# Denominators by chunk, small steps off VectorE, and written-out orders for the first and last five pairs

### What is the reference?

```python
def xattn(x, kv_cache, wq, wk, wv, wo):
    q, k_new, v_new = x @ wq.T, x @ wk.T, x @ wv.T
    k, v = concat([kv_cache, k_new], 1), concat([kv_cache, v_new], 1)
    return softmax(q @ k.T / sqrt(256)) @ v @ wo.T
def attn(x):                       # 16 heads of 16
    q, c = x @ W_q.T, x @ W_dkv.T  # c: 64 wide
    k, v = c @ W_uk.T, c @ W_uv.T
    return (softmax(causal(q @ k.T) / 4) @ v) @ W_o_w.T + W_o_b
def qlinear(x, w):
    ws = mean(abs(w)) + EPS;            wq = clip(round(w / ws), -1, 1)
    xs = max(abs(x), -1) / 127 + EPS;   xq = clip(round(x / xs), -128, 127)
    return (xq @ wq.T) * xs * ws
def ffn(x):
    return qlinear(silu(qlinear(x, w_gate)) * qlinear(x, w_up), w_down)
x = x + xattn(layernorm(x), ctx_2048, wq, wk, wv, wo)
x = x + attn(layernorm(x))
x = x + ffn(layernorm(x))
```

### What does the change do?

The denominators of the latent attention are taken in two chunks of 64 columns in place of one of 128. Four small steps leave VectorE: the addition of EPS to the variance (to GpSimd), the rounding of the normalised input of the MLP (to ScalarE), the gate's scale (to GpSimd), and the last addition (the scaling to ScalarE, the sum to GpSimd). PSUM banks are dealt out anew, and waits are written out at each call. The calls of the first and last five pairs are written out in an order of their own on all engines; six steps between them remain a loop, with another order and other lags. SyncE's loads wait for the last reader of their buffer, call by call, and stand in another order. The diff, cut to its core:

```diff
             def load_down(p):
-                if p == 0:
-                    sp.wait_ge(s["wquant01_made"], 2)
 ...
             def load_ctx0(p):
+                if p >= 2:
+                    sp.wait_ge(s["scores_mm0"], due(p - 2))
 ...
             def load_rows0(p):
+                if p >= 2:
+                    sp.wait_ge(s["values_mm0"], due(p - 2))
 ...
-            load_x_ln(0); load_consts(0); load_wqk(0); load_ctx0(0)
-            load_ctx1(0); load_wv(0); load_x_ln(1); load_rows0(0)
-            load_rows1(0); load_rows2(0); load_mixed(0); load_last(0)
-            load_x_res(0); load_ctx0(1); load_weights(0); load_ctx1(1)
-            load_x_ln(2); load_rows0(1); load_rows1(1); load_rows2(1)
-            load_mixed(1); load_gate_up(0); load_ctx0(2); load_ctx1(2)
 ...
+            load_ctx0(0); load_consts(0); load_wqk(0); load_x_ln(0)
+            load_gate_up(0); load_ctx1(0); load_x_ln(1); load_wv(0)
+            load_ctx0(1); load_ctx1(1); load_rows0(0); load_rows2(0)
+            load_rows1(0); load_x_ln(2); load_ctx1(2); load_last(0)
 ...
             def latent_values(p):
 ...
-                for t in range(2):
-                    for b in range(2):
-                        for j in range(4):
-                            mm = pe.matmul(pv_banks(b)[quarter(j), P:2 * P], one_block[half(b), HD * (1 - t):HD * (1 - t) + QUARTER],
-                                           prob_h[half(b), j, :, :, t, :].rearrange("p n c q -> p c n q"),
-                                           start=(t == 0), stop=(t == 1), skip_group_check=True)
+                for c in range(DC):
+                    for t in range(2):
+                        for b in range(2):
+                            for j in range(4):
+                                mm = pe.matmul(pv_banks(b)[quarter(j), P + c * HALF:P + (c + 1) * HALF],
+                                               one_block[half(b), HD * (1 - t):HD * (1 - t) + QUARTER], prob_h[half(b), j, :, c, t, :],
+                                               start=(t == 0), stop=(t == 1), skip_group_check=True)
 ...
             def sum_gate_up(p):
-                pe.wait_ge(s["rsum1_made"], due(p + 1))
-                if p == 0:
-                    pe.wait_ge(s["wabs01_made"], 1)
+                pe.wait_ge(s["exp_done"], due(p + 2))
 ...
             def step(t):           # TensorE, now for six steps only
-                up_0(t - 14)
-                keys(t - 9)
-                queries(t - 9)
-                down(t - 15)
 ...
-            for t in range(8, 31):
-                step(t)
+                scores1(t - 11)
+                values2(t - 12)
+                gather_max(t - 11)
 ...
+            turn_xn1(0); keys(0); queries(0); scores0(0)
+            scores1(0); gather_max(0); turn_xn1(1); new_values(0)
+            keys(1); queries(1); new_values(1); add_sums(0)
+            scores1(1); scores0(1); values2(0); values1(0)
 ...
+            values0(1); gather_max(2); turn_xn2(0); values3(1)
+            values1(1); turn_xn1(3); sum_gate_up(0); add_sums(2)
 ...
+            for t in range(16, 22):
                 step(t)
 ...
+            latent_keys_values(13); latent_out(12); values2(15); latent_scores(13)
+            values1(15); gather_latent_max(13); values3(15); values0(15)
+            turn_xq(12); turn_xn2(14); up_1(12); gate_1(12)
 ...
+            up_1(14); turn_xq(15); gate_0(15); gate_1(15)
+            up_1(15); turn_hq(14); up_0(15); down(14)
+            turn_hq(15); down(15)
 ...
             def norm_stats(n, p, src):      # VectorE
-                dve.wait_ge(s[f"mean_made{n}"], due(p))
-                dve.tensor_scalar(var_eps[n][:], mean_var[n][:, 1:2], EPS, None, ALU.add).then_inc(s[f"var_made{n}"], 1)
 ...
-                dve.tensor_scalar(xn3[:], xn3[:], rxs[:], MAGIC, ALU.mult, ALU.add).then_inc(s["xq_rounded"], 1)
 ...
-            def gate_scale(p):
-                dve.wait_ge(s["xq_made"], due(p))
-                dve.tensor_scalar(cg[:], xs[:], gscale_half[:], None, ALU.mult).then_inc(s["cg_made"], 1)
 ...
-            def mlp_add(p):
 ...
-                dve.scalar_tensor_tensor(out=y_sb[p % 2][:], in0=bank(1)[:, 0:D], scalar=sd[:], in1=x2[p % 2][:],
-                                         op0=ALU.mult, op1=ALU.add).then_inc(s["y_made"], 1)
 ...
+            def round_xn3(p):               # ScalarE
 ...
+            def scale_down_out(p):
+                act.wait_ge(s["down_mm"], due(p))
 ...
+                act.activation(y_sb[p % 2][:], bank(2)[:, 0:D], ACT.Copy, scale=sd[:]).then_inc(s["y_scaled"], 1)
 ...
+            def root(n, p):                 # GpSimd
+                pool.tensor_scalar(var_eps[n][:], mean_var[n][:, 1:2], EPS, None, ALU.add).then_inc(s[f"var_made{n}"], 1)
 ...
+            def gate_scale(p):
+                pool.wait_ge(s["rxs_made"], due(p))
+                pool.tensor_scalar(cg[:], xs[:], gscale_half[:], None, ALU.mult).then_inc(s["cg_made"], 1)
 ...
+            def mlp_add(p):
+                pool.wait_ge(s["y_scaled"], due(p))
+                pool.tensor_tensor(y_sb[p % 2][:], y_sb[p % 2][:], x2[p % 2][:], ALU.add).then_inc(s["y_made"], 1)
```

More of the change, by code:

```diff
@@ L293, in store @@
                 sp.dma_start(out_pair[p], y_sb[p % 2][:]).then_inc(s[f"y_out{p % 2}"], 16)
-            load_x_ln(0); load_consts(0); load_wqk(0); load_ctx0(0)
-            load_ctx1(0); load_wv(0); load_x_ln(1); load_rows0(0)
-            load_rows1(0); load_rows2(0); load_mixed(0); load_last(0)
-            load_x_res(0); load_ctx0(1); load_weights(0); load_ctx1(1)
-            load_x_ln(2); load_rows0(1); load_rows1(1); load_rows2(1)
-            load_mixed(1); load_gate_up(0); load_ctx0(2); load_ctx1(2)
[L301 to L309, removed]
+            load_ctx0(0); load_consts(0); load_wqk(0); load_x_ln(0)
+            load_gate_up(0); load_ctx1(0); load_x_ln(1); load_wv(0)
+            load_ctx0(1); load_ctx1(1); load_rows0(0); load_rows2(0)
+            load_rows1(0); load_x_ln(2); load_ctx1(2); load_last(0)
+            load_mixed(0); load_weights(0); load_ctx0(2); load_x_res(0)
+            load_rows0(1); load_x_ln(3); load_rows1(1); load_mixed(1)
+            load_rows2(1); load_last(1); load_rows1(2); load_ctx1(3)
+            load_x_ln(4); load_ctx0(3); load_x_res(1); load_rows0(2)
+            load_rows2(2); load_last(2); load_mixed(2); load_ctx0(4)
+            load_ctx1(4); load_rows0(3); load_x_res(2); load_down(0)
+            load_rows2(3); load_x_ln(5); load_rows1(3); load_mixed(3)
+            load_last(3); load_ctx0(5); load_x_res(3); load_ctx1(5)
+            load_rows2(4); load_mixed(4); load_x_ln(6); load_last(4)
+            load_x_res(4); load_rows1(4); load_rows0(4); load_rows2(5)
+            load_rows0(5); load_mixed(5); load_rows1(5)
+            for p in range(6, 10):
+                load_ctx0(p)
+                load_ctx1(p)
+                load_x_ln(p + 1)
+                load_last(p - 1)
+                load_x_res(p - 1)
+                store(p - 6)
                 load_rows0(p)
@@ L495, in latents @@
+                pe.wait_ge(s["xn2_t_made"], due(p))
+                if 12 <= p < 14:
+                    pe.wait_ge(s["y_scaled"], due(p - 3))
                 for d in range(DC):
@@ L506, in latent_keys_values @@
                 pe.wait_ge(s["ckv_made"], due(p))
+                if 3 <= p < 15:
+                    pe.wait_ge(s["hq_t_made"], due(p - 3))
+                if 2 <= p < 9:
+                    pe.wait_ge(s["gated1"], due(p - 2))
+                if p == 10:
+                    pe.wait_ge(s["gated1"], due(p - 2))
+                if p >= 12:
+                    pe.wait_ge(s["gated1"], due(p - 2))
+                pe.wait_ge(s["o1_made"], due(p + 1))
+                if p == 13:
+                    pe.wait_ge(s["hidden_made0"], due(p - 2))
                 for i in range(4):
-                    pe.matmul(bank(0)[quarter(i), 0:D], ckv_t[half(0), quarter(i)], w_ukv_sb[half(0), :],
+                    pe.matmul(bank(3)[quarter(i), 0:D], ckv_t[half(0), quarter(i)], w_ukv_sb[half(0), :],
                               start=True, stop=True, skip_group_check=True)
@@ L585, in gate_0 @@
             def gate_0(p):
-                pe.wait_ge(s["shifted1"], due(p + 1))
+                if p < 7:
+                    pe.wait_ge(s["o1_t_made"], due(p + 3))
+                if p == 8:
+                    pe.wait_ge(s["o1_t_made"], due(p + 3))
+                if p == 11:
+                    pe.wait_ge(s["o1_t_made"], due(p + 3))
+                if p >= 15:
+                    pe.wait_ge(s["xq_t_made"], due(p))
+                pe.wait_ge(s["shifted0"], due(p + 1))
                 mlp_in(bank(4), w_gate_q, 0, "gate_mm0")
@@ L590, in up_0 @@
             def up_0(p):
+                if p < 11:
+                    pe.wait_ge(s["k2_t_made"], due(p + 2))
+                if p >= 12:
+                    pe.wait_ge(s["k2_t_made"], due(p + 2))
```

(255 more changed lines are left out.)

528 lines of the change are left out of this document (326 added, 202 removed).

### Where does the old version spend its time?

The page is one execution under the profiler, slowest core; times in us unless marked ns, Lnnn a source line. Parts: engine busy times, 40 slices in busy tenths (PEclk is TensorE's granted clock), DMA queues, the critical chain, the costliest instruction groups (busy, mean ns, idle before and its releaser), DMA issues.

```text
span 497.1 us, 17710 instructions
## 1 busy us (share of the span) xinstructions
PE 427.4 (86%) x7812; PEld 286.4 (58%) x7812; DVE 340.4 (68%) x731; ACT 180.0 (36%) x443; POOL 166.9 (34%) x220
## 2 busy tenths in 40 slices
PE   4669099898999999989799999999999999959643
PEld 3244056484757575756657576858585857646321
DVE  0313154276787877868687878888887888987973
ACT  2111315050616162515335252626161616324321
POOL 2101071534261606043252525252525232452220
PEclk9977679999999999999999999999999999997777
DMA  8996939988878888767778796969596953000000
GB/s 295 380 381 226 392 96 386 366 297 314 299 267 297 279 281 292 260 222 241 264 255 307 246 327 212 354 220 366 197 352 213 363 202 119 12 13 3 13 11 21
DMA packets 49308, 119.81 MB, mean 241 GB/s; under 512 B 4560, under 2 KB 31696, under 8 KB 48848
## 3 DMA queue, kind: packets, MB, share of 16 engines
q1 hardware_dynamic: 49232, 118.69, 68.1%
HBM read 116.57 MB, written 2.10 MB: 239 GB/s over the span
## 4 chain that ended last, share of the span: by engine, by line
PE 72%; DMA 7%; SPq 7%; DVE 6%; issue 5%; ACT 1%; POOL 1%; DVEq 0%; POOLq 0%
PE PS L369 16%; PE PS L358 15%; PE PS L351 8%; PE PS L345 7%; PE PS L375 6%; DMA ctx_t_sb<-in_ctx_new 5%; PE PS L533 3%; DMA last_sb<-in_ctx_last 2%; PE PS L616 2%; PE PS L561 2%; PE PS L339 2%; PE PS L566 2%; SPq L236 2%; PE PS L609 2%; DVE o_t L798 1%
## 5 line engine op out<-in xcount | busy, mean ns | idle before, releaser
L358 PE MATMUL PS<-ctx_t_sb,q_t 128*32 128x417 f32 x1024 | 99.1, 535 | 6.7 <-DMA ctx_t_sb<-in_ctx_new 5.2
L193 POOL TENSOR_TENSOR k_heads<-k_t,consts_sb 128x512 f32<-128x512 f32 x32 | 32.6, 1039 | 129.6 <-ACT k_t L1025 129.6
L358 PEld LDWEIGHTS PS<-ctx_t_sb,q_t 128*32 128x32 f32 x1024 | 34.0, 113 | 64.0 <-issue 52.3
L998 ACT ACTIVATE prob<-PS,minus_max 128x417 f32<-128x417 f32 x64 | 38.0, 607 | 86.3 <-DVE minus_max L709 86.3
L1118 POOL TENSOR_TENSOR rstd<-var_eps,minus_half 128x1 f32<-128x1 f32 x48 | 28.3, 590 | 95.6 <-DVE var_eps L677 95.6
L369 PE MATMUL PS<-rows_sb,prob_t 128*32 128x256 f32 x1024 | 58.9, 380 | 0.0
L1061 ACT ACTIVATE hidden<-hidden,numbers 128x1024 f32<-128x1024 f32 x16 | 18.4, 1148 | 106.2 <-DVE numbers L874 106.2
L369 PEld LDWEIGHTS PS<-rows_sb,prob_t 128*32 128x32 f32 x1024 | 38.1, 110 | 13.2
L681 DVE STREAM_TRANSPOSE prob_t<-prob 128x640 f32<-128x640 f32 (+1 forms) x32 | 33.1, 1035 | 18.2 <-ACT prob L998 18.2
L1121 POOL TENSOR_SCALAR xn<-x,mean_var,rstd 128x256 f32<-128x256 f32 x32 | 39.7, 1246 | 0.3
L798 DVE RECIPROCAL o_t<-PS 128x256 f32<-128x256 f32 x16 | 28.1, 1757 | 11.3 <-PE PS L566 11.3
(11 more groups left out here) (133 smaller groups left out, 916.5 us busy)
## 6 DMA issues: line engine op xcount, KB each, us to landing
rows_sb<-in_ctx_rows SPq DMA_DIRECT2D x64, 512.0 KB, 7.2
ctx_t_sb<-in_ctx_old SPq DMA_DIRECT2D x32, 834.0 KB, 9.4
ctx_t_sb<-in_ctx_new SPq DMA_DIRECT2D x32, 770.0 KB, 10.8
rows_end_sb<-in_ctx_rows SPq DMA_DIRECT2D x32, 512.0 KB, 5.2
x_ln<-in_x SPq DMA_DIRECT2D x16, 128.0 KB, 11.1
mixed_sb<-in_ctx_tail SPq DMA_DIRECT2D x32, 64.0 KB, 4.9
last_sb<-in_ctx_last SPq DMA_DIRECT2D x32, 64.0 KB, 9.5
x_res<-in_x SPq DMA_DIRECT2D x16, 128.0 KB, 7.3
```

The source lines that it names most:

```text
L193: return eng.tensor_tensor(dst, src.rearrange("p (b k) -> p b k", b=2).unsqueeze(2).to_broadcast([P, 2, GH, HALF]), head_rows.unsqueeze(1) ...
L358: mm = pe.matmul(bank(i)[quarter(g), 0:SLOTS], q_t[:, d, quarter(i)], ctx_t_sb[p % 2][b][:, g, d, :], start=(d == 0), stop=(d == DC - 1))
L998: ins = act.activation(prob[:, i, 1:1 + SLOTS], bank(i)[:, 0:SLOTS], ACT.Exp, bias=minus_max[:, i:i + 1], scale=1.0 / D ** 0.5, accum_out= ...
```

### What were the times without the change?

| | before |
|---|---|
| median of three runs | 499.28 us (498.35 to 502.78) |
| profiled execution's own time, and its span | 498.87 us, 497.1 us |
| TensorE busy | 427.4 us (86%) |
| VectorE busy | 340.4 us (68%) |
| ScalarE busy | 180.0 us (36%) |
| GpSimd busy | 166.9 us (34%) |
| DMA | 119.81 MB, mean 241 GB/s |
| chain that ended last, by engine | PE 72%, DMA 7%, SPq 7%, DVE 6% |

### What was predicted before the run?

The prediction took TensorE to bound the middle and VectorE to be busy 11.74 of 13 us in the drain, with the gain at the ends: 499 - 15 (fill) - 12 (drain) + 3 (denominators) = 475 us, range 458 to 490.

### Faster or slower?

The edit cost 2.2% of the run time.

The changed kernel takes 511.34 us (median of four runs, 507.76 to 514.56), the kernel before 500.43 us on the same chip: a ratio of 1.0215 with a 95% interval of 1.0129 to 1.0300. The profiled execution after took 514.56 us, its span is 512.7 us (before 498.87 and 497.1). Runs over 1.5% above the fastest of their kernel are left out of the ratios; only one kernel, the one with its block edges moved, had any.

The account below looks back on a forecast made before the run.

Parts of the forecast that it names:

- the term for the denominators: Middle of the run: denominators in 64-column pieces double the matmuls of line 566, costing 3 us over sixteen pairs.
- A second step: Middle of the run: the sum 499 - 15 - 12 + 3 counts no loss there for the written-out orders.
- The fill: Start, to 87 us: early weight loads remove TensorE's hole, transfers stay near 390 GB/s; 15 us gained.
- The gain in the drain: After the last cross-attention values: better interleaving brings 63.7 us to about 52 us, 12 us gained.
- The way to the other side: Middle: long in-order lists stall engines on semaphores, about 2.5 us a pair, ending near 505 us; slower by over 1%: 0.06.

### Why was the prediction wrong?

**The main cause.** The forecast was 475 us, the measured time 511.34 us against 500.43 before. The denominators by chunk cost more than everything else in the change gained. With the denominators put back into one matmul and all else kept, the kernel took 490.86 us, 1.8% below the kernel before. With the denominators by chunk alone, put into the kernel before, it took 527.02 us, 5.4% above it.

**How they cost it.** The chunks double the matmuls of this call. In an undisturbed pair the call and the one ahead of it then take 1.48 us where one matmul for all columns takes 1.36, in the written-out order: 2 us over sixteen pairs. The rest is in gaps and in the clock behind them. TensorE's code comes in packets of 16,384 bytes; the traces show it standing still inside a call, at places multiples of 256 recorded instructions (a block) apart, until 1.2 to 1.6 us after such a packet has landed. The kernel before had 10.4 us of these gaps at block edges, the changed one 29.6 us, the kernel before with the chunks alone 28.9 us. Behind most of the longer gaps the granted clock fell to half: 23.9 us of it between 87 and 430 us in the changed kernel, none there before.

**Why the code came late.** Two things meet: a stretch with many instructions in little time (256 recorded instructions in the latent values and denominators, 192 before), and packets that start late while the context loads run. With these loads cut to an eighth from the seventh pair on (the rest of the tiles keeps an earlier pair's data), and every instruction and wait as it was, the changed kernel took 487.61 us and its gaps behind 180 us fell from 21.2 to 7.2 us. The traces show what the traffic changes. Between 180 and 430 us a packet started 3.0 us (median) after TensorE had begun the block ahead of the one that the packet brings, and 0.8 us with the light loads; the packet itself took 1.1 us in both. The density shows too: gaps left out, the quickest block of 256 records there took 1.8 us in the changed kernel and 3.3 us in the one before. And with light loads in both, the chunks still cost 14.4 us (487.61 against 473.20 us with the denominators back). The kernel before gains from light loads too, 485.92 us against 501.91, though its gaps there were only 8.1 us, so some 5 us of that effect has another source, which stays open. Whether a packet that starts late was asked for late or was held up on its way is not shown.

**The step that failed** is the term for the denominators: "I count 3 us lost over sixteen pairs", taken from how long neighbouring matmuls of 64 columns take to issue. The matmuls' own time was near that, 2 us; with its gaps and the lower clock the term was 20.5 us in the new order and 27 us in the old. A hint stood in the profile of before: the old denominators had waited 5.0 us for "issue" in two gaps.

A second step failed with it: the sum has no loss in the middle for the written-out orders. From the last score matmul of the fourth pair to the last cross-attention values the trace before has 331.8 us, the changed kernel 367.1, and with the denominators back still 349.4, which is 17.6 us more than before. Gaps at block edges in that stretch make 10.4, 27.2 and 20.3 us, and the half clock lasts 0, 23.9 and 13.7 us.

**The fill was right.** 15 us were forecast from earlier weight loads and fuller transfers; the scores of the fourth pair ended at 82.3 us where they had ended at 99.4, 17 us earlier, and the hole of 12 us before the weight sum is gone. Up to 87 us the transfers ran at 365 GB/s where they had run at 308.

**The gain in the drain was set too high.** 12 us were forecast, from about 46 us of VectorE work there. From the last cross-attention values to the last output 63.7 us became 61.1, and 57.4 in the best case, with the denominators back and light loads. VectorE was busy for 43.0 us of the 61.1, near the estimate, but the drain did not shrink to that work: what remains is largely a chain from one engine to the next for the last pairs, and late code reached in there too (a gap of 1.43 us at 454.64 us).

**The way to the other side** that the prediction held the strongest was given a size of 505 us, by the middle losing about 2.5 us a pair, and the middle did lose about that (35.3 us). But the cause given, that the long lists stall the engines on each other's semaphores, is not what happened: of 17.0 us in which TensorE stood idle from 260 to 430 us, waits for another engine or a load ended 1.6 us (gaps of 1.22 and 0.33 us); nearly all of the rest is gaps at block edges. And with the denominators back and the loads light, the same written-out orders ran in 473.20 us, 12.7 us below the kernel before with the same light loads. That this is close to the 475 us of the forecast is chance, since the forecast was for full loads.

### What carries over to other kernels?

Count instructions and not only busy time: a matmul split in two costs little on the engine, but where many small ones follow each other (here 256 recorded instructions in 1.48 us), the engine can run out of code, and a gap marked "issue" inside one call is the sign. Lay such gaps against the packets of the instruction queue and count the instructions between them before blaming the order of the calls. The longer gaps can be paid twice: behind six of the seven longest of the changed kernel the clock fell to half.

### What did the runs show of the hardware?

- TensorE's code arrived in packets of 16,384 bytes, which took about 1.1 us each; matmuls resumed 1.2 to 1.6 us after a late one had landed, and the longest gap was 4.11 us. The page "Runtime: NRT & Kernel Launch" of the Trainium skill (section "Instruction fetch mechanics") holds this fetch to be mostly hidden; the traces here disagree, with 29.6 us of gaps.
- 128 instructions that do nothing of use, ahead of the first call, moved the gaps to other places of the program: 15 gaps with 30.6 us, again multiples of 256 records apart, in a run of 510.35 us.
- The clock did not fall behind every gap: the trace before has two of 2.46 and 2.51 us and the full clock behind both; after, it fell to half behind those of 1.86 us (at 148.62 us) and 4.11 us, and stayed full behind one of 2.74 us.
- Traffic lengthens the gaps: with the loads at an eighth the kernel before had none over 250 ns behind 180 us (8.1 us with full loads). Dense code still had some: the changed kernel kept 7.2 us of them, the longest 2.18 us.
- Packets of TensorE's code started later under heavy loads: in the changed kernel between 180 and 430 us a median of 3.0 us after the engine had begun the block ahead, against 0.8 us with the loads at an eighth.
